# Filler products taken out of the row-maximum stage of a language-model tower

## The chip, the cores and the metric

The program runs on the eight NeuronCores of one Trainium2 chip. Each core runs the same code on one of eight batches of tokens; there is no exchange between them. A core has five engines that run in parallel and wait for each other by semaphores: TensorE (PE, matrix products), VectorE (DVE), ScalarE (ACT), GpSimd (POOL) and SyncE (SP), which here only issues transfers. The metric is the device time of the slowest core, in microseconds (us). The profile also gives for every stretch of time the TensorE clock that was granted: 1.00 is 2.4 GHz, 0.50 is 1.2 GHz.

## The reference

A batch has 256 tokens and 256 channels. Three blocks follow each other:

```
h = embeddings[x] @ project_kernel                      # token block
h = h + linear_attention(layernorm(h))                  # 32 heads of 8 channels
h = h + masked_attention(layernorm(h))                  # 16 heads of 16 channels
```

The last block holds the change. Its heads have 16 channels, and it divides the tokens into two classes by how near their queries lie to a guide vector. The nearness is scaled by the smallest and largest value over all eight batches, which is why each core computes the first two blocks for all batches. A token attends to the tokens of its own class and to five register tokens; the register tokens attend once with either class:

```
sim    = (mean over heads of cos(q, guide), scaled to 0..1)
pos    = sim > 0.9
logits = (q * scale) @ k^T
l      = where(key in the query's class or a register, logits, -inf)
a      = softmax(l);  out = a @ v;  h + out @ W_proj + b_proj
```

The softmax subtracts each row's maximum, so the maxima of all 16 x 256 rows (and of the extra rows of the register tokens) are needed before any exponential.

## The kernel before

The instructions of each engine are written out by hand, in the order in which the engine runs them; semaphores set the rest. Up to about 85 us the kernel computes the token block, the linear attention and the nearness for all eight batches. Then the class of each token is found, a chain of small steps (to about 93 us). What follows is the stage of the row maxima.

Queries and keys lie in `q_st` and `k_st` as stacks of bf16 parts: 96 rows of parts, 2 rows that carry the class mask, 2 rows that later carry minus the row maximum. The heads are dealt with in 4 groups of 4; each group has 5 units, so there are 20 units, v = 0 to 19. The first unit of a group (v = 0, 5, 10, 15) holds the register rows of its four heads, packed beside each other; the other four hold one head each.

- `logits_by_query(v)`: TensorE writes the logits of a unit, queries on the partitions, into one of three PSUM banks in turn. It waits until VectorE has finished unit v - 3 (`max_ready`). For the first group the products of the 96 part rows (L1286, L1290) are apart from those of the 2 class rows (L1306, L1310), because the class rows come late; for v = 0 to 2 the part products are made ahead of the stage. From v = 5 on a unit is one product over 98 rows (L1315, register units L1321); v = 5 first waits for `class_in`, two small transfers that copy the class rows to the other heads (L294).
- VectorE reduces the unit from PSUM to the maxima, one instruction for each unit (L952, register units L955). This loop is the same for all 20 units.
- POOL splits the finished maxima of a group into two bf16 parts (L426, L428); `send_max(g)` turns them by small products on TensorE (L1332); ScalarE writes them negated to `mrow` (L596); SyncE copies that row into `q_st` (L299). `send_max(0)` stands after unit 7, `send_max(1)` after unit 12.
- After unit 13, TensorE alternates units 14 to 19 with `logits_by_key(h)` (L1342), the logits with keys on the partitions, from which ScalarE makes the exponentials (L605). The first needs group 0's copied row. After unit 19 come the weighted values (L1353), the normalisation and the output product.

`keep_warm(n, bank)` (L1036) issues n products of a constant tile of ones with itself, 128 x 128 in f32, into a bank whose content nobody reads. The profile shows each of them as two records. They are issued at five places earlier in the program (L1030 sets how many), the last of them eight between the class products (L1405) and unit 0. In the row-maximum stage `keep_warm(WARM_MAX, BL)` stands behind each of the units 0 to 12.

Of the kernel before, what the change touches and what calls it, by code (L numbers as in the profile page):

```python
# [33 lines left out]
def lm_tower(nc, x, embeddings, tok_kernel, tok_kernel_t, attn_qkv_t, attn_proj_bias, attn_proj_t, attn_bias,  # L34
# [29 lines left out]
    with ExitStack() as ctx:  # L64
# [961 lines left out]
        def _(pe):  # L1026
# [2 lines left out]


            WARM_TOK, WARM_GRAM = 6, 2
            WARM_SUM, WARM_CLASS, WARM_PUT, WARM_MAX = 2, 2, 8, 1

            def keep_warm(n, bank):
                for _ in range(n):
# [479 lines left out]
```

How the kernel before makes its waits and increments, by code:

```python
        @block.sync  # L256
        def _(sp):
            sp.dma_start(ids[:, :], x).then_inc(ids_in, 16)
            sp.dma_start(guide[:, :], ffn_g.unsqueeze(0).to_broadcast([P, C])).then_inc(g_in, 16)
            sp.dma_start(fq[:, :, 0:C], ffn_qkv[:, 0:C].rearrange("(k p) n -> p k n", p=P)).then_inc(fq_in, 16)
            sp.dma_start(aproj_b[:, :, :], attn_proj_bias.rearrange("(k p) n -> p k n", p=P)).then_inc(projb_in, 16)
            sp.dma_start(aqkv[:, :, C:3 * C],
                         attn_qkv_t[:, C:3 * C].rearrange("(k p) n -> p k n", p=P)).then_inc(akv_in, 16)
            sp.wait_ge(const_pool, 4)
            sp.dma_start(aqkv[:, :, 0:C], attn_qkv_t[:, 0:C].rearrange("(k p) n -> p k n", p=P)).then_inc(aq_in, 16)
            sp.dma_start(tok[:, :], tok_kernel).then_inc(tok_in, 16)
            sp.dma_start(aproj_t[:, :, :], attn_proj_t.rearrange("(k p) n -> p k n", p=P)).then_inc(projt_in, 16)
# [2 lines left out]
            sp.dma_start(fproj[:, :, :], ffn_proj.rearrange("(k p) n -> p k n", p=P)).then_inc(fproj_in, 16)  # L272
            sp.dma_start(b_ffn[:, :], ffn_bias.unsqueeze(0).to_broadcast([P, C])).then_inc(bffn_in, 16)
            for part, ready in enumerate((part0_ready, part1_ready, part2_ready)):
                sp.wait_ge(ready, 1)
                for i, (img, slot) in enumerate(((q_img, part), (k_img, PARTS - 1 - part))):
                    for k in range(KC):
# [9 lines left out]
            sp.wait_ge(class_put, 2)
            for st in (q_st, k_st):
```

## Time and profile before

| | us |
|---|---|
| median of 3 runs | 127.28 (125.67 to 128.83) |
| profiled execution | 125.06 |
| its span on the slowest core (core 0) | 123.3 |
| spans of cores 0 to 7 | 123.3, 122.0, 123.2, 120.3, 121.8, 122.3, 119.0, 120.8 |
| busy on core 0: TensorE, VectorE, ScalarE, GpSimd | 110.3, 82.9, 57.7, 44.8 |
| unit 0 to first product with keys on the partitions, core 0 | 95.54 to 104.27 |

A busy TensorE here means that some record of it was open; filler products count as busy. The span is shorter than the execution's time by what lies before the first and after the last instruction.

### The profile page before, as it was taken

To read this page: it belongs to the slowest core of one execution; us is meant where nothing else is said; L and a number is where in the kernel's file an instruction comes from. 1 tells how busy PE (TensorE), PEld (TensorE's weight loads), DVE (VectorE), ACT (ScalarE), POOL (GpSimd) and SP (SyncE) were. 2 spreads that over 40 slices of the span, in tenths; PEclk is the share of its full clock that TensorE was granted. 3 is DMA by queue.
4 is the path that set the end of the run, shared out by engine and by line. 5 is a ranking of instruction groups with operands and counts; after the bars stand their busy time and mean duration, and the time that the engine had idled before them with its cause. 6 is when DMAs were issued, how large, how long until landed. Compare 5 with 4: busy or idle time off the path is not lost.

```text
span 123.3 us, 2623 instructions; the slowest of 8 cores (119.0 to 123.3 us)
## 1 busy us (share of the span) xinstructions
PE 110.3 (89%) x985; PEld 89.1 (72%) x985; DVE 82.9 (67%) x272; ACT 57.7 (47%) x119; POOL 44.8 (36%) x68
## 2 busy tenths in 40 slices
PE   5706799999999999999999999989969999999971
PEld 5604358887899989998998989886858578534450
DVE  1125615637863999979949898988761789956752
ACT  4001024737632767845577775733361011997410
POOL 2888798004884089481415741200000011100000
PEclk9985559999999999999999999999999999999996
DMA  3899974000010001010002033299900000000002
GB/s 54 54 233 275 206 219 175 23 5 3 21 48 21 0 3 45 0 33 15 5 0 69 16 96 78 64 139 144 164 8 5 5 0 7 1 1 1 5 0 85
DMA packets 7172, 7.17 MB, mean 58 GB/s; under 512 B 828, under 2 KB 6296, under 8 KB 7064
## 3 DMA queue, kind: packets, MB, share of 16 engines
q1 hardware_dynamic: 6376, 5.83, 24.9%
q0 software_dynamic: 512, 1.05, 3.2%
q8 instruction: 8, 0.13, 0.5%
q10 hardware_dynamic: 272, 0.13, 0.4%
q14 instruction: 4, 0.03, 0.1%
HBM read 5.91 MB, written 1.05 MB: 56 GB/s over the span
## 4 chain that ended last, share of the span: by engine, by line
PE 80%; DMA 9%; DVE 5%; issue 2%; SPq 1%; ACT 1%; DVEq 0%
PE ps L1072 9%; DMA aqkv<-in_attn_qkv_t 9%; PE ps L1138 8%; PE ps L1064 7%; PE ps L1105 6%; PE ps L1036 6%; PE ps L1079 5%; PE ps L1342 4%; PE ps L1353 4%; PE ps L1197 3%; PE ps L1315 2%; PE ps L1113 2%; PE ps L1173 2%; PE ps L1094 2%; PE ps L1376 2%
## 5 line engine op out<-in xcount | busy, mean ns | idle before, releaser
L320 POOL DMA_INDIRECT emb<-in_embeddings,ids x16 | 15.4, 960 | 5.1 <-issue 2.7
L372 POOL TENSOR_TENSOR gq_part<-gq_part,gq_bias 128x544 f32<-128x544 f32 x6 | 8.2, 1359 | 19.0 <-ACT gq_part L486 18.9
L1036 PE MATMUL ps<-ones 128*128 128x128 f32 x66 | 13.0, 325 | 1.3 <-DVE kv L630 1.3
L493 ACT ACTIVATE kv<-ps,rs 128x512 f32<-128x512 f32 x16 | 10.9, 688 | 3.9 <-PE ps L1072 3.7
L1036 PEld LDWEIGHTS ps<-ones 128*128 128x128 f32 x66 | 10.4, 223 | 2.7 <-DVE kv L630 1.3
L952 DVE TENSOR_REDUCE mx<-ps 128x2 f32<-128x512 f32 x16 | 10.3, 688 | 1.1 <-PE ps L1306 0.8
L605 ACT ACTIVATE ex<-ps 128x522 f32<-128x522 f32 x16 | 9.0, 603 | 1.8 <-PE ps L1342 1.6
L1105 PE MATMUL ps<-vk,q_t 128*128 128x144 f32 x64 | 9.2, 286 | 0.0
L1105 PEld LDWEIGHTS ps<-vk,q_t 128*128 128x128 f32 x64 | 8.4, 190 | 0.0
L762 DVE TENSOR_SCALAR den<-ps,eps_sd 128x32 f32<-128x32 f32 x16 | 3.3, 247 | 5.8 <-PE ps L1105 5.7
L1072 PE MATMUL ps<-qkv_emb_hi,emb_t_hi 128*128 128x512 f32 x16 | 7.2, 447 | 0.0
L472 ACT ACTIVATE gq_sq<-gq 128x512 f32<-128x512 f32 x7 | 4.4, 629 | 5.2 <-DVE gq L704 5.2
L503 ACT ACTIVATE mix_t_hi<-ps 128x512 fp32r<-128x512 f32 x7 | 4.2, 597 | 5.2 <-PE ps L1113 5.2
L596 ACT ACTIVATE mrow<-ps 8x261 bf16<-8x261 f32 x4 | 1.5, 370 | 10.4 <-PE ps L1332 10.4
L1072 PE MATMUL ps<-qkv_emb_hi,emb_t_lo 128*128 128x512 f32 x16 | 6.3, 393 | 0.0
L1072 PE MATMUL ps<-qkv_emb_lo,emb_t_hi 128*128 128x512 f32 x16 | 6.3, 391 | 0.0
L673 DVE TENSOR_TENSOR emb_t_lo<-ps,emb_t_hi 128x256 fp32r<-128x256 f32 x8 | 3.3, 416 | 4.0 <-ACT emb_t_hi L444 4.0
L444 ACT ACTIVATE emb_t_hi<-ps 128x256 fp32r<-128x256 f32 x8 | 3.0, 380 | 6.3 <-PE ps L1044 6.3
L1342 PE MATMUL ps<-q_st,k_st 100*128 100x261 bf16 x32 | 5.8, 279 | 0.0
L1064 PE MATMUL ps<-gq_gram_hi,emb_t_hi 128*128 128x400 f32 (+1 forms) x16 | 5.5, 344 | 0.1
L1138 PE MATMUL ps<-gq_mix_hi,mix_t_hi 128*128 128x272 f32 x28 | 5.0, 301 | 0.6 <-ACT mix_t_hi L503 0.4
L415 POOL COPY q_st<-q_st 96x80 bf16<-96x80 bf16 x1 | 0.3, 274 | 14.3 <-DMA k_st<-k_image 14.3
(255 smaller groups left out, 310.0 us busy)
## 6 DMA issues: line engine op xcount, KB each, us to landing
fqkv<-in_ffn_qkv SPq DMA_DIRECT2D x1, 768.0 KB, 11.6
aqkv<-in_attn_qkv_t SPq DMA_DIRECT2D x1, 512.0 KB, 10.5
q_image<-qk_parts SPq DMA_DIRECT2D x6, 64.0 KB
k_image<-qk_parts SPq DMA_DIRECT2D x6, 64.0 KB
q_st<-q_image SPq DMA_DIRECT2D x1, 384.0 KB, 6.4
k_st<-k_image SPq DMA_DIRECT2D x1, 384.0 KB, 8.1
aproj_b<-in_attn_proj_bias SPq DMA_DIRECT2D x1, 257.0 KB, 8.6
fq<-in_ffn_qkv SPq DMA_DIRECT2D x1, 256.0 KB, 7.8
```

The lines of the kernel that those rows point to most:

```text
L320: nc.gpsimd.indirect_dma_start(out=emb[:, n, :], out_offset=None, in_=embeddings, in_offset=bass.IndirectOffsetOnAxis(ap=ids[:, n:n + 1].b ...
L372: nc.gpsimd.tensor_tensor(gq_part[:, b % 3, :, :], gq_part[:, b % 3, :, :], gq_bias[:, :].unsqueeze(1).to_broadcast([P, T, GW]), ALU.add). ...
L493: nc.scalar.activation(kv[:, t, :, :, 0:QP].rearrange("p k j c -> p (k j) c"), ps[:, BK + t, :].rearrange("p (k c) -> p k c", c=QP), ACT.R ...
L605: nc.scalar.activation(ex[g % 2][:, h % GH, :, :], ps[:, bank:bank + T, 0:NQ], ACT.Exp).then_inc(ex_ready, 1)
L952: nc.vector.tensor_reduce(mx[:, g, i:T * GH:GH], ps[:, bank, :].rearrange("p (t q) -> p t q", t=T), axis=AX.X, op=ALU.max).then_inc(max_re ...
L1036: mm(ps[:, bank, 0:P], ones[:, :], ones[:, :], start=True, stop=True)
L1064: ins = mm(ps[:, BD + t, cols], emb_tile(b, t, e), gq_gram[w][:, cols], start=(e + w == 0), stop=(e == 1))
L1072: ins = mm(ps[:, BK + t, :], emb_tile(b, t, e), qkv_emb[w][:, C:3 * C], start=(e + w == 0), stop=(e == 1))
L1079: ins = mm(ps[:, BQ, m * S:(m + 1) * S], qkv_emb[w][:, m * P:(m + 1) * P], emb_t[e][:, b, :], start=(e + w == 0), stop=(e == 1))
L1105: ins = mm(ps[:, BN + t, k * (P + AH):(k + 1) * (P + AH)], q1_t[:, k, t * P:(t + 1) * P], vk[:, k, :], start=True, stop=True)
L1138: ins = mm(ps[:, BD + t, 0:GW], mix_t[e][:, k, t * P:(t + 1) * P], gq_mix[w][:, k, :], start=(b > 0 and e + w + k == 0), stop=(e == 1 and ...
L1342: ins = mm(ps[:, BL + T * (h % 2) + t, 0:NQ], k_st[:, h, t * P:(t + 1) * P], q_st[:, h, :], start=True, stop=True)
```

## The change

One number is changed: the count of filler products behind each of the units 0 to 12 goes from one to none. All other filler products stay.

```diff
             WARM_TOK, WARM_GRAM = 6, 2
-            WARM_SUM, WARM_CLASS, WARM_PUT, WARM_MAX = 2, 2, 8, 1
+            WARM_SUM, WARM_CLASS, WARM_PUT, WARM_MAX = 2, 2, 8, 0
 
             def keep_warm(n, bank):
                 for _ in range(n):
                     mm(ps[:, bank, 0:P], ones[:, :], ones[:, :], start=True, stop=True)
```

On TensorE, in the stage of the row maxima, the instruction order of the first six units (L1310 is unit 0, L1306 the class products of units 1 to 4, L1321 unit 5) changes like this:

```order
 L1310 MATMUL ps<-k_st,q_st 32x256 x4
-L1036 MATMUL ps<-ones 128x128
-L1306 MATMUL ps<-k_st,q_st 128x256 x2
-L1036 MATMUL ps<-ones 128x128
-L1306 MATMUL ps<-k_st,q_st 128x256 x2
-L1036 MATMUL ps<-ones 128x128
+L1306 MATMUL ps<-k_st,q_st 128x256 x4
 L1286 MATMUL ps<-k_st,q_st 128x256 x2
 L1306 MATMUL ps<-k_st,q_st 128x256 x2
```

Nothing else moves: the 13 filler products between unit 0 and `send_max(1)` are gone, and the order on the other four engines is the same as before.

## Rows read from the trace of the kernel before

**Rows 1.** The page, parts 1 and 2: busy time, and TensorE's clock in 40 slices

```profile
PE 110.3 (89%) x985; PEld 89.1 (72%) x985; DVE 82.9 (67%) x272; ACT 57.7 (47%) x119; POOL 44.8 (36%) x68
PEclk9985559999999999999999999999999999999996
```

**Rows 2.** Stretches of core 0: start:end, length, busy of each engine, clock, DMA, GB/s

```profile
95.50:99.50 4.00, 4.00 (x28) 2.25 (x26) 2.75 (x5) 0.00 (x0) 0.20 (x1) 1.00 0.03 4
99.50:104.00 4.50, 4.50 (x44) 3.60 (x42) 4.30 (x9) 0.38 (x1) 1.12 (x6) 1.00 0.00 1
104.00:107.50 3.50, 3.47 (x34) 2.27 (x31) 3.47 (x8) 3.04 (x7) 0.40 (x2) 1.00 0.02 6
```

**Rows 3.** Timeline, core 0, TensorE: start, length in us, engine, line, what

```profile
95.54 0.29 PE L1310 MATMUL ps<-k_st,q_st 2*32 2x256 bf16 x4
95.76 0.49 PE L1036 MATMUL ps<-ones 128*128 128x128 f32 x2
96.18 0.39 PE L1306 MATMUL ps<-k_st,q_st 2*128 2x256 bf16 x2
...
99.57 0.29 PE L1321 MATMUL ps<-k_st,q_st 98*32 98x256 bf16 x4
...
101.10 0.28 PE L1332 MATMUL ps<-ident_bf,mxs 128*8 128x128 bf16 x2
...
104.04 0.39 PE L1315 MATMUL ps<-k_st,q_st 98*128 98x256 bf16 x2
104.27 0.39 PE L1342 MATMUL ps<-q_st,k_st 100*128 100x261 bf16 x2
```

**Rows 4.** Timeline, core 0, VectorE; in brackets the idle time before and its releaser

```profile
95.88 0.42 DVE L955 TENSOR_REDUCE mx<-ps 128x1 f32<-128x256 f32 x1 [2.50 <-PE ps L1310]
96.60 1.43 DVE L952 TENSOR_REDUCE mx<-ps 128x2 f32<-128x512 f32 x2 [0.30 <-PE ps L1306]
...
99.26 0.69 DVE L952 TENSOR_REDUCE mx<-ps 128x2 f32<-128x512 f32 x1 [0.26 <-PE ps L1306]
99.92 0.42 DVE L955 TENSOR_REDUCE mx<-ps 128x1 f32<-128x256 f32 x1
100.54 2.49 DVE L952 TENSOR_REDUCE mx<-ps 128x2 f32<-128x512 f32 x4 [0.20 <-PE ps L1315]
102.94 0.41 DVE L955 TENSOR_REDUCE mx<-ps 128x1 f32<-128x256 f32 x1
103.28 2.48 DVE L952 TENSOR_REDUCE mx<-ps 128x2 f32<-128x512 f32 x4
```

**Rows 5.** Timeline, core 0, POOL and SP's queue: the way of group 0's maxima

```profile
100.36 0.21 POOL L428 TENSOR_TENSOR mxs<-mx,mxs 128x12 bf16<-128x12 f32 x1
...
101.82 8.81 SPq L299 DMA_DIRECT2D q_st<-mrow  x4
```

**Rows 6.** Core 1, a stretch of the same stage, columns as in Rows 2

```profile
97.10:100.30 3.20, 3.20 (x17) 2.53 (x17) 1.86 (x4) 0.38 (x1) 0.56 (x3) 0.50 0.00 0
```

**Rows 7.** Timeline, core 1, TensorE, the same stage

```profile
92.63 0.29 PE L1310 MATMUL ps<-k_st,q_st 2*32 2x256 bf16 x4
...
97.35 0.64 PE L1315 MATMUL ps<-k_st,q_st 98*128 98x256 bf16 x2
97.78 0.64 PE L1036 MATMUL ps<-ones 128*128 128x128 f32 x2
...
102.91 0.39 PE L1342 MATMUL ps<-q_st,k_st 100*128 100x261 bf16 x2
```

**Rows 8.** Core 0, stretches of 0.2 us; the last column is what the transfers moved

```profile
96.40:96.60 0.20, 0.20 (x3) 0.10 (x1) 0.00 (x0) 0.00 (x0) 0.19 (x1) 1.00 0.12 18
...
96.80:97.00 0.20, 0.20 (x3) 0.09 (x2) 0.20 (x1) 0.00 (x0) 0.00 (x0) 1.00 0.00 0
```

**Rows 9.** Core 0, longer stretches: early in the kernel, and after unit 19

```profile
13.20:18.50 5.30, 5.26 (x9) 2.84 (x10) 1.56 (x5) 0.87 (x2) 4.64 (x11) 0.50 0.94 209
...
107.50:117.00 9.50, 9.41 (x101) 4.07 (x100) 6.13 (x27) 6.77 (x13) 0.00 (x0) 1.00 0.00 1
```

## The prediction

> **What bounds the stage now.** I read the page first. TensorE is open 89% of the span and its clock is granted in full from the seventh slice to the last but one on core 0 [rows 1]. But busy counts the fillers too, so the page can't say whether TensorE or VectorE sets the pace where they are taken out. The table of stretches is the next view: in the first half of the stage (95.5 to 99.5) VectorE works 2.75 of 4.0 us, in the second (99.5 to 104.0) 4.30 of 4.50, and between 104.0 and 107.5 it works 3.47 of 3.50 [rows 2]. So VectorE is the bound from about 100 us to 107.5 us, and something else is before.
>
> The timelines say what. A reduction of a full unit takes 0.69 us, but four in a row take 2.49, so the next starts after (2.49 - 0.69) / 3 = 0.60 us; after a register unit the next starts 103.28 - 102.94 = 0.34 us later [rows 4]. That is VectorE's own pace: 4 x 0.60 + 0.34 = 2.74 us for a group of five, which is just what lies between 100.54 and 103.28. In group 0 it's slower: from 95.88 to 100.54, six units on, it takes 4.66 us, and ahead of the reductions stand idle times of 0.20 to 0.30 us that TensorE ended [rows 4]. There TensorE's queue is too long: between unit 0's product (95.54) and unit 1's (96.18) lies a filler (95.76), and unit 1's reduction starts 0.42 us after its product does [rows 3, 4].
>
> **The change, step by step.**
>
> *Removed: 13 fillers, group 0.* A filler holds the queue from 95.76 to 96.18, 0.42 us, product, issue and waiting together [rows 3]. Without it units 1 and 2 need 0.22 us of products each (as 104.04 to 104.27, [rows 3]), and units 3 and 4, which have two products, 0.44 us plus up to 0.2 for their two waits. Both are near or under VectorE's 0.60. So VectorE's own pace rules from unit 0 on. Unit 0 is reduced at 95.88 as now; unit 5 follows after 0.34 + 4 x 0.60 = 2.74, at 98.62, and unit 6 after 0.34 more, at 98.96. Today it starts at 100.54. **Gain 1.58 us.** The bank waits don't eat it: unit 4 needs the bank of unit 1, free at 96.22 + 0.69 = 96.91, and its products end their 0.44 + 0.2 at 97.6, before VectorE comes to it at 98.02.
>
> *Removed: the fillers behind units 5 to 12.* VectorE has no idle time after 100.54 [rows 4]; they gain nothing beyond that, as VectorE's work covers them.
>
> *What moves along.* Unit 4's reduction ends at 98.71 instead of 99.95. POOL's two steps end 100.57 - 99.95 = 0.62 later [rows 4, 5], so `send_max(0)` can go at about 99.5, 1.6 earlier than its 101.10 [rows 3]. Unit 8 stands behind it, would be ready at about 100.1 and is wanted at 98.96 + 2 x 0.60 = 100.16: it just fits, and a few hundredths may be lost. ScalarE's row and SyncE's issue follow by the same 1.6 us, from 101.82 to 100.2 [rows 5]; the first key product, which needs that row, stands 2.45 us behind the issue now and moves by the same, so this margin stays. From there to the end the order is the same, and there is no transfer that arrives at a fixed time. The 1.58 us go through to the end.
>
> *The clock.* This is what can cost. The trace of the kernel before doesn't show the stage without fillers, so I bound it. Nearest rows for "nothing lost": core 0, full clock throughout. Nearest for a loss: core 1, with the very same instructions and fillers, was granted 0.50 between 97.1 and 100.3 [rows 6], after a stretch in which TensorE never idled but did mostly small products. There two products take 97.78 - 97.35 = 0.43 us instead of 0.22, and unit 0 to the first key product takes 102.91 - 92.63 = 10.28 us, against 104.27 - 95.54 = 8.73 on core 0: 1.55 us lost [rows 3, 7]. So the stage stands near the edge with fillers, and without them TensorE works 0.22 of each 0.60 us from unit 5 to 13. I expect most cores to be given 1.2 GHz once, for as long as core 1 was: the 3.2 us of [rows 6] and a little more, say 3.4.
>
> What that costs depends on where it falls. From unit 5 to 13 it's almost free now: 0.43 us of products in VectorE's 0.60; only units 3 and 4 (0.86 and their waits) lose 0.3 each, and a `send_max` with the unit behind it 0.1 to 0.2. But after the first key product (102.7 in the new order) a query and a key product together take 0.43 + 0.44 = 0.87 us, 0.27 over VectorE's pace, for each pair. Four pairs fit into 3.4 us: 1.1 us at most, and 0.2 for `send_max`. The bounds are 0 and 1.3 us; a fall needs some time of low work first, so it starts in the second half of the stage and its end reaches into the key products, rather the middle of the two: I take 0.7.
>
> *Sum.* -1.58 + 0.7 = -0.9 us on the profiled execution: 125.06 becomes 124.2. The median of the runs is 127.28, 2.2 us above that execution; set against it, **126.4 us**, ratio 0.993. The forecast's own bounds are 1.58 less 0 to 1.3: 125.7 to 127.0.
>
> The Trainium skill ("TensorE: Matmul & The Clock Gate", the table "Why this matters for your kernels") ties a drop of the clock in mid-kernel to idle gaps between bursts of matmuls. By that rule the change costs nothing, since no gap in the new stage is as long as one reduction, and the time would be the first rival's. Core 1's row speaks against it: its clock fell with TensorE open all the time [rows 6].
>
> **The rivals.**
>
> *The clock stays full.* The fillers were never what held it, the bf16 products are. For it: seven of eight cores at 1.00 in this stage, and the short stage between eight fillers and the dense key products. Against: core 1. Then all 1.58 us are gained: 125.7 us.
>
> *Slower: the half clock lasts.* At the start of the kernel core 0 stayed at 0.50 for three whole slices of the page, some 9 us [rows 1], although TensorE was open 5.26 of the last 5.30 us of it [rows 9]. If here too one low stretch is followed by a second, about 6.8 us at half clock, it covers the key products (1.1 to 1.3 us lost) and 3 us of the part behind unit 19, where TensorE is open 9.41 of 9.50 us [rows 9] and half of the time is lost: 1.5. Net -1.58 + 2.8 = +1.2: 128.5 us. It decides from the point at which half clock reaches over 1 us beyond unit 19 (107.5 now, about 106 then). Against: core 1's ended after 3.4 us in thin work.
>
> *The class rows take the filler's place.* Unit 5 waits for two transfers whose last packets run between 96.6 and 96.8 [rows 8]. It's issued at 99.57 now [rows 3] and could be at 97.6. If they count as landed only shortly before 99.57, VectorE's unit 5 stays at 99.92 and only 0.62 - 0.34 = 0.28 is left: 127.0. Against: nothing is moved after 96.8, so 0.8 us remain for the landing to be told.
>
> *The slowest core gains nothing visible*, because the core on which the clock falls worst is now the slowest: 127.3.
>
> **How the numbers follow.** Forecast 0.50; full clock 0.22; half clock lasts 0.12; class rows 0.08; slowest core 0.08. The first two and the last two lie from 125.7 to 127.3. The runs of before spread from 125.67 to 128.83, so a median of a few may lie 1 us off on either side: the range is 124.7 to 128.1 and leaves out most of the slower rival. This kernel's measurement can tell about 2%, 2.5 us, from no change. No case reaches 2% faster by itself, and only the longest half clock comes near 2% slower; what the spread adds gives faster 0.08, within 0.87, slower 0.05.
>
> **What would show it.** In the new profile the reductions of units 0 to 6 should take 3.1 us without idle times (gain step); the class and `send_max` steps are right if no idle over 0.1 stands before units 5 and 8. If idle times of 0.2 or more stay there on cores at full clock, the pace was not TensorE's queue. The clock step is right if several cores show 0.50 for some 3.4 us between about 99 and 106 us and their pairs of query and key products run at 0.87; wrong if all show 1.00, or if 0.50 goes on behind unit 19. The whole is wrong if the first key product comes 1.6 us sooner and the end does not.

## The result and the profile after

The changed kernel is slower: 128.69 us median (128.48 to 129.38) against 126.69 us for the kernel before (125.67 to 128.83), a ratio of 1.021 with the interval 1.014 to 1.028, so slower beyond the noise, by about 2%. Ratios here and below are taken from the executions in the faster of the program's two states, medians from all. The profiled execution took 128.53 us with a span of 126.6 us on core 3; the spans of cores 0 to 7 are 122.3, 124.8, 123.4, 126.6, 124.3, 125.1, 125.1 and 122.8 us. The forecast was 126.4 us (124.7 to 128.1), a little faster than before; it was set against the 127.28 us that was then the median of the kernel before.

The page of the changed kernel, parts 1 and 2, answers to [rows 1]:

```profile
PE 113.3 (89%) x959; PEld 88.2 (70%) x959; DVE 81.8 (65%) x272; ACT 58.3 (46%) x119; POOL 44.9 (35%) x68
PEclk9999999999999999999999999999959655579999
```

TensorE has 26 records fewer, the 13 fillers, and yet is open 3 us longer (core 3 here, core 0 before, in a span 3.3 us longer). The clock line says why: two dips stand where the line of before had none, a short one in the 30th slice and a long one from the 32nd to the 36th.

The same core shows both in stretches, with the time between them in the middle (start:end, length, busy of each engine with its count, clock, DMA):

```profile
92.10:95.30 3.20, 3.20 (x17) 2.98 (x15) 0.49 (x1) 0.46 (x1) 0.27 (x1) 0.50 0.03 5
95.50:98.80 3.30, 3.30 (x32) 1.54 (x30) 1.88 (x4) 0.00 (x0) 0.20 (x1) 1.00 0.02 4
99.00:112.40 13.40, 13.16 (x73) 5.85 (x74) 10.14 (x20) 5.58 (x11) 1.52 (x8) 0.50 0.01 2
```

Every core had the long dip: 10.2 us of half clock on six cores, 13.7 us on cores 3 and 4. It begins 4.5 to 5.4 us behind unit 0 on the six, 2.3 to 2.6 us behind it on cores 3 and 4, and ends only when the weighted values (L1353) are under way. TensorE is open for 13.16 of the 13.40 us: this is not a clock that stays low because the engine idles. Nor did an idle engine bring it down here: in the 3.30 us ahead of the fall TensorE was open throughout. On the six cores it was open for 2.4 to 2.7 of the 3.3 us ahead, with idle times of 0.2 us that VectorE ended.

Now the stage itself, on core 0 of the changed kernel, which had no short dip. First VectorE's reductions (start, length, and in brackets the idle time and its releaser), to be read against [rows 4]:

```profile
93.25 0.42 DVE L955 TENSOR_REDUCE mx<-ps 128x1 f32<-128x256 f32 x1 [2.50 <-PE ps L1310]
93.59 2.47 DVE L952 TENSOR_REDUCE mx<-ps 128x2 f32<-128x512 f32 x4
95.98 0.41 DVE L955 TENSOR_REDUCE mx<-ps 128x1 f32<-128x256 f32 x1
96.31 2.47 DVE L952 TENSOR_REDUCE mx<-ps 128x2 f32<-128x512 f32 x4
...
101.28 0.69 DVE L952 TENSOR_REDUCE mx<-ps 128x2 f32<-128x512 f32 x1 [0.17 <-PE ps L1315]
102.07 0.42 DVE L955 TENSOR_REDUCE mx<-ps 128x1 f32<-128x256 f32 x1
103.03 0.69 DVE L952 TENSOR_REDUCE mx<-ps 128x2 f32<-128x512 f32 x1 [0.54 <-PE ps L1315]
```

The gain came exactly as worked out: from unit 0 to unit 6 it takes 96.31 - 93.25 = 3.06 us (forecast 3.08, before 4.66), and the idle times are gone. But behind 101 us they are back, longer, and TensorE ends them. Its timeline there, on the same core:

```profile
92.91 0.29 PE L1310 MATMUL ps<-k_st,q_st 2*32 2x256 bf16 x4
...
95.02 0.29 PE L1321 MATMUL ps<-k_st,q_st 98*32 98x256 bf16 x4
...
100.17 0.65 PE L1342 MATMUL ps<-q_st,k_st 100*128 100x261 bf16 x2
100.61 0.63 PE L1315 MATMUL ps<-k_st,q_st 98*128 98x256 bf16 x2
101.03 0.64 PE L1342 MATMUL ps<-q_st,k_st 100*128 100x261 bf16 x2
...
105.93 1.10 PE L1353 MATMUL ps<-ex,v_st 128*32 128x261 f32 x8
```

A key product and a query product take 101.03 - 100.17 = 0.86 us together, against VectorE's 0.60. The stages compare like this (us; before is core 0, with which all its cores agree within 0.1 in each row, but for core 1 in the second and core 4 in the last, 6.67):

| | before | changed, core 0 | changed, core 3 |
|---|---|---|---|
| extrema turned (L1393) to unit 0 | 5.24 | 5.24 | 6.81 |
| unit 0 to first key product | 8.73 | 7.26 | 7.46 |
| first key product to first weighted values | 3.37 | 5.76 | 5.77 |
| weighted values to output product | 9.21 | 9.89 | 10.33 |
| output product to the end | 6.47 | 6.47 | 6.50 |

On core 0: -1.47 + 2.39 + 0.68 = +1.6 us. On core 3 a further 1.57 us are lost ahead of unit 0, in the short dip. That dip stands ahead of the first instruction that the change touches (more on it below).

### The profile page after: what moved, and what is told of

It reads as the page before. It is cut to its first block, busy times and chain, and to the rows that moved or that the text cites. A ratio compares the mean times of both kernels' runs of the same rounds, so it can differ in the third digit from the quotient of the medians.

```text
span 126.6 us, 2571 instructions; the slowest of 8 cores (122.3 to 126.6 us)
## 1 busy us (share of the span) xinstructions
PE 113.3 (89%) x959; PEld 88.2 (70%) x959; DVE 81.8 (65%) x272; ACT 58.3 (46%) x119; POOL 44.9 (35%) x68
## 4 chain that ended last, share of the span: by engine, by line
PE 78%; DMA 9%; DVE 7%; issue 2%; SPq 1%; ACT 1%; DVEq 0%
PE ps L1072 9%; DMA aqkv<-in_attn_qkv_t 9%; PE ps L1138 8%; PE ps L1064 7%; PE ps L1105 6%; PE ps L1315 5%; PE ps L1342 5%; PE ps L1079 5%; PE ps L1353 4%; PE ps L1036 4%; PE ps L1197 3%; PE ps L1173 2%; PE ps L1113 2%; PE ps L1094 2%; PE ps L1376 2%
## 5 line engine op out<-in xcount | busy, mean ns | idle before, releaser
L320 POOL DMA_INDIRECT emb<-in_embeddings,ids x16 | 15.4, 963 | 4.8 <-issue 2.3
L1036 PE MATMUL ps<-ones 128*128 128x128 f32 x40 | 8.9, 395 | 1.3 <-DVE kv L630 1.3
L1036 PEld LDWEIGHTS ps<-ones 128*128 128x128 f32 x40 | 8.0, 297 | 1.5 <-DVE kv L630 1.3
L1342 PE MATMUL ps<-q_st,k_st 100*128 100x261 bf16 x32 | 7.5, 350 | 0.0
L1315 PE MATMUL ps<-k_st,q_st 98*128 98x256 bf16 x24 | 7.2, 413 | 0.2 <-DVE mx L952 0.2
L1342 PEld LDWEIGHTS ps<-q_st,k_st 100*128 100x128 bf16 x32 | 3.2, 119 | 3.7 <-ACT ex L605 1.7
```

What stands on the lines that cost most here:

```text
L320: nc.gpsimd.indirect_dma_start(out=emb[:, n, :], out_offset=None, in_=embeddings, in_offset=bass.IndirectOffsetOnAxis(ap=ids[:, n:n + 1].b ...
L1036: mm(ps[:, bank, 0:P], ones[:, :], ones[:, :], start=True, stop=True)
L1315: ins = mm(ps[:, bank, t * S:(t + 1) * S], q_st[0:ROW_MAX, h, t * P:(t + 1) * P], k_st[0:ROW_MAX, h, :], start=True, stop=True)
L1342: ins = mm(ps[:, BL + T * (h % 2) + t, 0:NQ], k_st[:, h, t * P:(t + 1) * P], q_st[:, h, :], start=True, stop=True)
```

## The experiments

Two questions had to be told apart: where in the stage fillers are needed, and what about them keeps or brings back the clock. Each code cut shows only the lines that differ; where a kernel also changes what stands behind the units, the text says so. "In the full clock" below always means 1.00 from unit 0 to the weighted values.

### Fillers behind some units only

```diff
-                keep_warm(WARM_MAX, BL)
+                keep_warm(int(v >= 5), BL)
```

This is the first run; the second has `v < 5`.

> One f32 filler product behind each of units 5 to 12, none behind units 0 to 4. Theory A (the fillers of units 0 to 4 only lengthen TensorE's queue, those of units 5 to 12 hold the clock and are hidden under VectorE): the clock stays at 1.00 from unit 0 to the weighted values on at least 6 cores, unit 0 to the first key product takes 7.2 us (8.73 before), first key product to first weighted values 3.4 us, and the time is about 1.5 us under the kernel before, ratio 0.985 to 0.99. Theory B (the early fillers hold the clock as well, since what counts is the work in the whole stage): the clock falls to 0.50 on half of the cores or more, ratio 1.00 to 1.02.

> One f32 filler product behind each of units 0 to 4, none behind units 5 to 12. Theory A: the queue of TensorE sets the pace up to unit 5 as before (4.0 us from unit 0 to unit 5) and the clock still falls on most cores in the key products, ratio 1.02 to 1.03, worse than the change itself, since nothing is gained. Theory B (work in the whole stage): it falls on some cores and for a shorter time than with no filler at all, ratio 1.00 to 1.01.

With fillers behind units 5 to 12 alone the median was 125.66 us beside 127.01 us for the kernel before; the runs left too few for a ratio. In its profile three cores stayed in the full clock and took 7.01 us from unit 0 to the first key product and 3.47 to the weighted values, 1.6 us less than before. On the other five the clock fell twice, once in the class chain ahead of unit 0 and once just behind unit 5's product, each time for 3.4 us. Theory A holds for the pace, but not for "at least six cores": that half of the cores or more would fall is what theory B had said.

With fillers behind units 0 to 4 alone the ratio was 1.018 (1.002 to 1.034), not told apart from the 1.021 of the changed kernel, which theory A had it exceed. Unit 0 to unit 5 took 4.03 us as before, and seven of eight cores fell to half clock around the first key product, six for 6.8 us and one for 10.2; first key product to weighted values took 5.07 to 5.76 us. So the early fillers lengthen TensorE's queue and don't hold the clock where it's needed, as theory A has it. On the one core that stayed in the full clock unit 0 to the weighted values took 8.30 + 3.49 us, 0.3 less than before and 1.3 more than with the late fillers alone: most of the 1.6 us is theirs. They do delay and shorten the fall (6.8 instead of 10.2 us), which the rival had right.

The repeat of the first one, with more rounds:

> The kernel with one f32 filler behind each of units 5 to 12 and none behind 0 to 4, once more for an interval. It gained 1.6 us on cores at full clock and lost up to 1.4 us in the units 0 to 4 where the clock had fallen in the class chain. Theory: ratio 0.985 to 0.995, clearly under 1. Rival (the falls in units 0 to 4 eat the gain on the slowest core): 0.995 to 1.005.

Ratio 0.997 (0.994 to 1.000), in the rival's range. Two stretches on core 2 of this run, one in the class chain and one in units 6 to 9, beside one of core 0, which had no dip:

```profile
91.60:94.80 3.20, 3.20 (x16) 3.01 (x15) 0.30 (x1) 0.28 (x1) 0.00 (x0) 0.50 0.05 8
98.50:101.70 3.20, 3.20 (x18) 2.54 (x17) 2.60 (x5) 0.38 (x1) 0.56 (x3) 0.50 0.00 0
```

```profile
91.50:98.50 7.00, 7.00 (x62) 4.62 (x61) 6.60 (x13) 0.43 (x2) 1.32 (x7) 1.00 0.02 3
```

Core 0 needs 7.01 us from unit 0 to the first key product, core 2 8.36 us, and core 2 has lost 1.58 us before. The expectation put the later loss into units 0 to 4; it lies behind them, where at half clock a query product and its filler (0.43 us each) are too long for VectorE's 0.60. Six cores fell in the stage, one of which (core 1) had not fallen in the class chain. Since the slowest core is timed, a dip that hits only some cores takes nearly all of the gain.

### What kind of product holds the clock, and what brings it back

The next kernel again has fillers behind units 5 to 12 alone, each now two bf16 products over 96 rows:

```diff
+            def fill_bf16(n, bank):
+                for _ in range(n):
+                    mm(ps[:, bank, 0:S], q_st[0:ROW_CLASS, 0, 0:P], k_st[0:ROW_CLASS, 0, :], start=True, stop=True)
...
-                keep_warm(WARM_MAX, BL)
+                fill_bf16(2 * int(v >= 5), BL)
```

> Like the run with fillers behind units 5 to 12 alone, but each filler is two bf16 products over 96 rows and 256 columns of real queries and keys instead of one f32 product of ones; they take TensorE for the same 0.22 us. If it is the time that TensorE works which holds the clock, this is the same as with the f32 fillers: clock 1.00, ratio 0.985 to 0.99. If the kind of product matters (f32 over all 128 rows counts for more than bf16 over 96), the clock falls on most cores and the ratio is 1.01 to 1.02.

Ratio 1.043 (1.026 to 1.060), the slowest of all. But the profile is split: six cores stayed in the full clock and were fast (spans 117.6 to 121.7 us, 6.99 us from unit 0 to the first key product); two fell, after a dip in the class chain, and stayed low for 17 us (spans 125.3 and 128.9). A stretch of core 3:

```profile
98.40:115.20 16.80, 16.80 (x94) 8.85 (x95) 10.90 (x21) 5.88 (x12) 1.54 (x8) 0.50 0.01 2
```

TensorE was open in every moment of it. With f32 fillers in the same places, five cores fell and all five came back after 3.4 us. In the repeated run it was six, and all six came back after 3.4 us. So neither expectation was right: these products hold a full clock, and don't bring a lost one back.

To look at the return alone, the next four kernels leave out the eight fillers ahead of unit 0, which makes the clock fall early on every core (on all 40 cores of these and of a fifth, between 2.8 us ahead of unit 0 and 4.1 us behind it), and differ only in the fillers behind units 5 to 12, one f32 product of ones in the first and two products of `fill` in the others. With less ahead of unit 0, unit 5 now waits 0.7 to 1.5 us for the class rows on 22 of the 40 cores:

```diff
-            WARM_SUM, WARM_CLASS, WARM_PUT, WARM_MAX = 2, 2, 8, 1
+            WARM_SUM, WARM_CLASS, WARM_PUT, WARM_MAX = 2, 2, 0, 1
```

> The eight fillers between the class products and unit 0 are left out, so that the clock falls ahead of unit 0 or early in the stage on most cores; one f32 filler of ones behind each of units 5 to 12. It asks what brings the clock back. All theories: it is back to 1.00 within about 3.4 us of the fall, as on five cores of the run with fillers behind units 5 to 12 alone, or after 6.8 us where the fall comes before unit 0.

> The same without the eight fillers, but the fillers behind units 5 to 12 are two bf16 products over 96 rows. If it is the time that TensorE works which brings the clock back, this is like the f32 run. If bf16 or 96 rows are too little, half clock goes on into the weighted values on every core where it fell, 13 us or more, and the slowest span is 5 us or more longer than with f32 fillers.

> The same with bf16 fillers over all 128 rows (parts of the queries and keys). If the count of rows matters, the clock comes back as with f32 (3.4 to 7 us); if it is bf16 that matters, half clock goes on for 13 us or more as with 96 rows.

> The same with fillers of rounded f32 (one pass) over all 128 rows, two of 256 columns. If any f32 counts, the clock comes back as with the f32 fillers of four passes; if only the four passes do it, half clock goes on as with bf16.

And, because the fillers of 96 and of 128 rows read different tiles, the fifth cuts the rows of the same tile:

```diff
-                    mm(ps[:, bank, 0:S], qk_parts[:, 0, 0, 0:P], qk_parts[:, KC, 0, :], start=True, stop=True)
+                    mm(ps[:, bank, 0:S], qk_parts[0:96, 0, 0, 0:P], qk_parts[0:96, KC, 0, :], start=True, stop=True)
```

> As the run without the eight fillers and with bf16 fillers over 128 rows behind units 5 to 12, but the same two products read only the first 96 of the 128 rows of the same tile. If the rows decide, half clock goes on for 17 us or more, into the weighted values, as with the 96 rows of the stacked queries and keys. If it was the data of that other tile, the clock comes back after 3.4 to 10.2 us as with 128 rows.

| filler behind units 5 to 12 | profiled execution, us | half clock on the 8 cores, us | back before the weighted values |
|---|---|---|---|
| f32, 128 rows | 127.09 | 3.4 to 13.7 | 8 of 8 |
| rounded f32, 128 rows | 126.28 | 6.8 to 10.2 | 8 of 8 |
| bf16, 128 rows | 125.24 | 3.4 to 10.2 | 8 of 8 |
| bf16, 96 rows (stacked q, k) | 129.61 | 17.1 to 20.5 | 0 of 8 |
| bf16, 96 rows of the 128-row tile | 131.36 | 17.1 to 23.9 | 0 of 8 |

These times are single executions (a second one of the fourth kernel took 129.77 us); the kernel before took 126.45 us beside the first four and 126.69 (median) beside the fifth, which ran in a later session. The last two rows of the table against the third are the answer. A stretch of the 128-row kernel (core 2) and one of the 96-row kernel with the same tile (core 1), both from the fall to the return, both with TensorE open nearly throughout:

```profile
96.10:102.70 6.60, 6.36 (x36) 3.77 (x37) 3.86 (x7) 0.38 (x1) 1.12 (x6) 0.50 0.00 1
```

```profile
95.60:112.40 16.80, 16.80 (x96) 8.86 (x95) 10.07 (x18) 5.78 (x11) 1.29 (x7) 0.50 0.01 2
```

And the fillers in them (L1040), which take the same time at half clock, so that the rows of the two kernels differ in nothing but the 128 and the 96:

```profile
97.50 0.63 PE L1040 MATMUL ps<-qk_parts 128*128 128x256 bf16 x2
97.93 0.63 PE L1319 MATMUL ps<-k_st,q_st 98*128 98x256 bf16 x2
```

```profile
97.52 0.63 PE L1040 MATMUL ps<-qk_parts 96*128 96x256 bf16 x2
```

The fourth kernel, from the same session as the third, says the same with the other tile. So the count of rows decides here: bf16 alone does not keep the clock low, and neither does the choice of tile. F32 over 96 rows was not tried. From unit 5 the clock took 3.6 to 9.9 us to return on the 24 cores with 128 rows and 15.4 to 19.3 us on the 16 with 96. That the three 128-row kinds fall somewhat apart (f32 up to 13.7 us) isn't settled: one profile each, and where the fall begins differs from core to core. Nor was it tried where between 100 and 128 rows the return begins. My earlier expectation that f32 would bring the clock back within 6.8 us was too short for four cores of that run, and the 3.4 to 7 us for bf16 over 128 rows for five.

### More work in the key products

The changed kernel, without fillers behind its units, but with one f32 filler ahead of each of the first six key products:

```diff
             def logits_by_key(h):
+                if h < 6:
+                    keep_warm(1, BL + T * (h % 2))
```

> No filler behind units 0 to 12 (as in the changed kernel), but one f32 filler product ahead of each of the first six key products, into the bank that the key product then overwrites. The clock will have fallen before. If it stays low there because bf16 products at half clock are too little work for it to return, it returns some us earlier than in the changed kernel (half clock for 3.4 to 7 us instead of 10.2 to 13.7) and the ratio is 1.00 to 1.01, although six fillers cost 0.2 to 0.4 us each. If a fall in this place lasts 10 us whatever TensorE is given, the fillers only add: ratio 1.03 to 1.04.

Ratio 1.014 (1.009 to 1.019). In the profile half clock lasted 6.8 us on four cores and 10.2 us on four, where the changed kernel had 10.2 to 13.7. None of its cores fell in the class chain, so it is to be held against the 10.2 us. Work over 128 rows shortened the dip on half of the cores, which fits the theory; it had given 3.4 to 7 us for all. The fillers' own cost makes the ratio end between what the two theories gave. Weighted values to output product is back to 9.20 us (9.89 to 10.46 in the changed kernel), but first key product to weighted values takes 6.3 to 7.8 us.

### The dip ahead of unit 0

The class chain is the same in all these kernels. In the one profile of the kernel before no core has a dip there, in that of the changed kernel two, in the repeated run five of eight; over all eight profiles of kernels with this chain and its fillers as they were, 26 of 64 cores. TensorE idles 1.1 us for the extrema (L1393) and then does small products, and on those cores the clock falls 2.1 to 2.7 us behind L1393. Then the eight fillers take 3.6 us instead of 2.0, with unit 0 behind them. Core 2 of the repeated run, and core 3 of the next kernel, which puts four fillers into that idle time:

```profile
88.82 0.27 PE L1393 MATMUL ps<-ident,ext 128*2 128x128 f32 x1 [1.12 <-DVE ext L922]
...
91.31 3.60 PE L1036 MATMUL ps<-ones 128*128 128x128 f32 x16
```

```profile
88.74 1.05 PE L1036 MATMUL ps<-ones 128*128 128x128 f32 x8
90.03 0.27 PE L1394 MATMUL ps<-ident,ext 128*2 128x128 f32 x1 [0.23 <-DVE ext L922]
...
92.51 2.05 PE L1036 MATMUL ps<-ones 128*128 128x128 f32 x16
```

```diff
+            keep_warm(4, 1)
             pe.wait_ge(v2_ready, 1)
             pe.wait_ge(ext_ready, 2)
```

> Fillers behind units 5 to 12 alone, and four f32 fillers ahead of the product that turns the extrema (L1393), where TensorE idles for 1.1 us. The clock falls some 2.4 us behind that product on some cores, and the eight fillers then take 3.6 us instead of 2.0. Theory (that idle time is what lets it fall there): no core has a fall in the class chain, ratio 0.975 to 0.99. Rival (the fall comes from the small products of the chain itself): as many falls as without, ratio 0.99 to 1.00.

> The same with two bf16 products over all 128 rows in place of each f32 filler behind units 5 to 12. If the rows are what holds and restores the clock, ratio 0.985 to 0.995, no worse than with the f32 fillers, and no core stays at half clock for over 7 us after unit 0. If the f32 filler has something of its own: at least one core in eight stays at half clock for 10 us or more, ratio 1.02 to 1.04 as with 96 rows.

> Both: bf16 fillers over 128 rows behind units 5 to 12, and the four f32 fillers ahead of the turned extrema. Theory: as the run with the four fillers and f32 behind the units, within 0.5%: ratio 0.975 to 0.99. Rival (the two kinds of filler differ): apart by over 1%.

| fillers | median, us (before 125.78) | ratio |
|---|---|---|
| f32 behind units 5 to 12 | 125.23 | 0.997 (0.994 to 1.000) |
| bf16, 128 rows, behind units 5 to 12 | 125.23 (123.38 to 135.57) | too few runs for one |
| f32 behind 5 to 12, four ahead of L1393 | 123.42 | 0.982 (0.976 to 0.988) |
| bf16, 128 rows, and four ahead of L1393 | 123.30 | 0.980 (0.976 to 0.984) |

With the four fillers no core of either profile fell in the class chain or in the stage. Fifteen of the sixteen cores took 5.23 or 5.24 us from the turned extrema to unit 0 (one took 5.34), and all took 6.99 to 7.01 us from there to the first key product. One stretch of core 3 of the first of them:

```profile
86.00:102.00 16.00, 15.66 (x131) 12.20 (x130) 11.13 (x35) 4.00 (x9) 1.60 (x8) 1.00 0.28 36
```

The medians of the two kinds of filler are within 0.1% of each other, as expected, and the bf16 ones left no core at half clock for over 3.4 us at a time behind unit 0. The four fillers both take the idle time away and add work over 128 rows; which of the two keeps the clock there was not told apart. These two kernels are the fastest of the study, and faster than both the kernel before and the changed one.

Last, the changed kernel with the same four fillers and nothing else:

> No filler behind any unit, as in the changed kernel, and four f32 fillers ahead of the product that turns the extrema. Theory (the stage itself lets the clock fall and can't bring it back): no fall in the class chain, but on nearly all cores half clock for 10.2 us from the middle of the stage, ratio 1.01 to 1.02. Rival (the fillers were needed only because the clock chain ahead had gone low): clock 1.00 through the stage, ratio 0.98.

Ratio 1.007 (1.002 to 1.011), less than I expected. The class chain stayed in the full clock on all eight cores, and all eight had 10.2 us of half clock in the stage, as this stretch of core 5:

```profile
100.00:110.10 10.10, 9.86 (x54) 4.63 (x54) 7.76 (x15) 4.37 (x9) 0.96 (x5) 0.50 0.01 3
```

So the long dip belongs to the stage without fillers. The dip ahead of it, which the four fillers remove, may account for the rest of the changed kernel's 1.021, as far as two ratios from different sessions compare. In the same way the 1.007 stands against the 0.982 of the kernel that has, besides, the fillers behind units 5 to 12: these are worth some 2.5%. Whether the kernel before has that dip in its longer executions isn't seen, since only one of them was profiled.

## Why the prediction was wrong

- **What bounds the stage: right.** TensorE's queue set the pace in group 0, VectorE's in the rest.
- **The gain of the fillers, -1.58 us: right.** Measured 4.66 - 3.06 = 1.60 us from unit 0 to unit 6 on core 0. `send_max` and the bank waits cost nothing visible at full clock; 7.01 + 3.47 us on the cores at full clock, which have the late fillers, against 8.73 + 3.37 before is 1.62.
- **The class rows: rightly given little, but nearer than thought.** In the changed kernel unit 5 went 3.5 us after the second transfer's issue, and nothing waited. In the kernels without the eight fillers, unit 5 did wait for it on 22 of 40 cores, and went 2.8 to 2.9 us after the issue; so 0.6 us of margin was left.
- **The clock falls once on most cores: right in kind.** It fell on all, on six in the second half of the stage, as forecast, and on cores 3 and 4 ahead of it; these two had also fallen once in the class chain.
- **How long it stays low, 3.4 us: this is the step that failed.** It was 10.2 to 13.7 us. I took the length from core 1 of the kernel before [rows 6], as if it belonged to the place. But that core came back in a stage that still had its 128-row fillers, one of which stands in [rows 7] itself. In the changed kernel the dip meets products over 98 and 100 rows, and over 128 rows only the few small ones of `send_max`, and they don't bring the clock back: the runs with 96 rows stayed low for 17 us and more, and those with 128 rows came back. The return came 1.7 to 3.0 us into the weighted values, the next large products over 128 rows; that it waited for their rows is inferred from the filler runs, since these products are also f32 and follow each other more closely. The term "0 to 1.3 us, taken 0.7" measured +3.2 us on core 0 against cores at full clock: 0.25 ahead of the first key product, 2.29 from there to the weighted values (5.76 against 3.47) and 0.68 behind. The price of a pair was right (0.86 against 0.87 us); but all six pairs and a whole `send_max` lay in the dip, not four pairs.
- **The rival that the half clock lasts** had the sign and the lasting half clock, and its evidence, the start of the kernel [rows 9], deserved more than 0.12; why it lasts it did not say. It was worked out for 6.8 us as +1.2 us net; with 10.2 us core 0 shows +1.6. That these are near is partly luck: ahead of the weighted values it gave 1.1 to 1.3 us and the runs 2.5, behind them 1.5 and the runs 0.68. So is its 128.5 us beside the measured 128.69, in which the slowest core also has the short dip.
- **The rule of the Trainium skill** ("TensorE: Matmul & The Clock Gate", "Why this matters for your kernels") ties a drop in mid-kernel to idle gaps between bursts. It doesn't fit the stage: core 3 fell after 3.30 us in which TensorE was open throughout, and stayed at half clock with it open for 13.16 of 13.40 us. In the class chain there is a gap, of 1.1 us, and with fillers in it no core fell; but the gaps that the page warns of are longer, so this is no proof of the rule.
- **The slowest core.** The sum was made for core 0, and the rival of the slowest core, given 0.08, only took the gain away. The slowest core is one with every dip: core 3 of the changed kernel had lost 1.57 us before the stage began.

## What to carry to other kernels

When filler products are taken out, price the fall of the clock and its return apart, and look at what comes next: if the next real products use fewer than all 128 rows, a lost clock may not come back although TensorE never idles. Put fillers where another engine is the bound (here behind units 5 to 12, under VectorE's 0.60 us) and into real idle time of TensorE ahead of a critical chain, and take them out where TensorE's own queue is the bound; that made 0.98 of the kernel before, where taking out all thirteen made 1.02. A filler that is hidden at full clock may not be at half clock, where it takes twice as long. And read every core: a dip on a few of the eight is a dip in the time.

## What the runs showed of the hardware that was not expected

- With bf16 fillers over 96 rows beside products over 98 and 100, the clock stayed at 0.50 until the weighted values on 16 of 16 cores, on one of them with TensorE open for 16.80 of 16.80 us; with fillers over 128 rows it was back before them on 24 of 24 cores, in bf16, rounded f32 and f32 alike.
- What kept a full clock did not bring a lost one back: with 96-row fillers six cores kept 1.00 through the whole stage, while two, which had fallen in the class chain, had returned and fell again at unit 5, stayed at 0.50 for 17 us.
- The half clock makes the eight f32 fillers ahead of unit 0 take 3.60 us instead of 2.05, so fillers meant to guard a stage delay it by 1.6 us when the clock is already gone.
